# Quantised attention: the block-diagonal keys written head by head with a mask number per partition

## The diff under test

The two products per pair (one per group, 1536 elements per partition, the keys repeated by a zero step and multiplied by a full mask laid out in advance) become six multiplications by one number per partition, one per head: each reads the pair's 512 key elements of both groups as they lie and writes 32 runs of 16 elements, a run per image and group, 96 elements apart. The number is 1 on the head's partitions and 0 elsewhere. The semaphore counts rise from 2 to 6 per pair (`HG` is 6). The full mask is still written by ScalarE in the stage before, but no longer read.

```diff
                 def keys(n):
                     dve.wait_ge(k5, n + 1)
                     wait(dve, s_ps5, n - 1)
-                    shape = [EH, 2 * IPT, HG, S]
-                    for g in range(2):
-                        nc.vector.tensor_tensor(
-                            kbd16[:, n % 2, g, :, :].rearrange("p b (m j) -> p b m j", m=HG),
-                            k16[:, n % 2, g, :].rearrange("p (b j) -> p b j", j=S).unsqueeze(2).broadcast_to(shape),
-                            kmask16[:, :, :].unsqueeze(1).broadcast_to(shape), ALU.mult).then_inc(k_ready[n % 2], 1)
+                    images = k16[:, n % 2, :, :].rearrange("p g (b j) -> p (g b) j", j=S)
+                    for m in range(HG):
+                        to = kbd16[:, n % 2, :, :, m * S:(m + 1) * S].rearrange("p g b j -> p (g b) j")
+                        nc.vector.tensor_scalar(to, images, hmask[:, m:m + 1], None, ALU.mult)\
+                            .then_inc(k_ready[n % 2], 1)
...
-                    pe.wait_ge(k_ready[n % 2], 2 * (n // 2 + 1))
+                    pe.wait_ge(k_ready[n % 2], HG * (n // 2 + 1))
...
-                    wait(act, k_ready[n % 2], 2 * (n // 2))
+                    wait(act, k_ready[n % 2], HG * (n // 2))
```

## What the kernel has to compute

```python
qkv = fake_quant(x) @ fake_quant(w_qkv) + b_qkv
qkv = qkv.reshape(B, N, 3, H, hd).transpose(2, 0, 3, 1, 4)
q, k, v = (qkv[0], qkv[1], qkv[2])
attn = jnp.einsum('bhnd,bhmd->bhnm', fake_quant(q), fake_quant(k))   # the scores
attn = attn * scale
attn = fake_quant(jax.nn.softmax(attn, axis=-1))
out = jnp.einsum('bhnm,bhmd->bhnd', attn, fake_quant(v))
out = out.transpose(0, 2, 1, 3).reshape(B, N, C)
out = fake_quant(out) @ fake_quant(w_proj) + b_proj
```

## The kernel as it stood

| what | before |
|---|---|
| median of 3 runs | 775.66 us (774.94 to 776.75) |
| profiled execution | 775.14 us, span 772.9 us |
| VectorE busy over the span | 420.0 us (54%) |
| scores stage, 451.00 to 466.50 us: VectorE, ScalarE, TensorE busy | 15.22, 15.03, 3.33 us of 15.50 |
| last part of it, 466.50 to 475.00 us: VectorE, ScalarE, TensorE busy | 8.04, 1.39, 0.83 us of 8.50 |

### Its profile

How to read it: one execution, slowest core, us unless ns; L and a number is a source line. 1 busy time by engine, 2 the same in 40 slices (tenths; PEclk the granted TensorE clock), 3 DMA queues, 4 the chain that set the end, 5 groups by cost and what they waited for, 6 DMA issues and landing times. The chain is left out here.

```text
span 772.9 us, 14518 instructions
## 1 busy us (share of the span) xinstructions
PE 643.9 (83%) x4576; PEld 466.0 (60%) x4576; DVE 420.0 (54%) x1102; ACT 268.5 (35%) x653; POOL 177.7 (23%) x190
## 2 busy tenths in 40 slices
PE   6699998949988999999928524587599999999991
PEld 6689997937854555555513213474267777777771
DVE  0156664158737566565666899687643444444440
ACT  0123333315731111111128794552033434444440
POOL 3021211040003000000034252000325444554432
PEclk9799998558968999999965555555899999999997
DMA  9733221255002000000000053888122233322323
GB/s 291 144 95 102 78 80 28 61 113 64 2 1 32 1 1 0 1 0 1 0 1 1 7 50 28 198 247 293 38 39 43 45 49 50 48 43 48 50 22 97
DMA packets 93958, 48.12 MB, mean 62 GB/s; under 512 B 68037, under 2 KB 86630, under 8 KB 93862
## 3 DMA queue, kind: packets, MB, share of 16 engines
q1 hardware_dynamic: 80498, 33.52, 18.5%
q0 software_dynamic: 10048, 11.51, 8.6%
q10 hardware_dynamic: 3348, 2.28, 1.2%
HBM read 35.52 MB, written 13.31 MB: 63 GB/s over the span
## 5 line engine op out<-in xcount | busy, mean ns | idle before, releaser
L1866 POOL DMA_INDIRECT sums_of<-xn,token_i x39 | 61.8, 1584 | 100.1 <-ACT xn L1844 94.7
L1775 PE MATMUL bank<-weights,big 128*128 x468 | 82.7, 327 | 1.4 <-ACT big L1835 1.4
L1027 DVE SCALAR_TENSOR_TENSOR h<-bank,comb,h 128x192 f32<-128x192 f32 x144 | 50.3, 411 | 59.0 <-PE bank L943 58.9
L1775 PEld LDWEIGHTS bank<-weights,big 128*128 128x128 f32 x468 | 75.1, 190 | 2.2 <-issue 2.2
L930 PE MATMUL bank<-xnT,weights 128*128 128x512 f32 x144 | 70.3, 612 | 0.5 <-PEq L488 0.5
L971 ACT ACTIVATE qks<-bank 128x512 f32<-128x512 f32 x36 | 21.5, 598 | 133.9 <-PE bank L934 130.2
L943 PEld LDWEIGHTS bank<-weights,qks 128*128 128x128 f32 x288 | 46.8, 193 | 30.6 <-issue 16.3
L943 PE MATMUL bank<-weights,qks 128*128 128x192 f32 x288 | 57.6, 344 | 4.2 <-DVE qks L1018 3.6
L1750 PE MATMUL bank<-qks,big 128*128 x156 | 57.0, 488 | 0.8 <-ACT big L1821 0.7
L1859 POOL DMA_INDIRECT xnT<-x_rows,token_i x39 | 38.2, 980 | 74.4 <-DVE token_i L1625 62.8
L1835 ACT ACTIVATE big<-bank,b1c 128x128 f32<-128x128 f32 x117 | 34.5, 365 | 46.7 <-PE bank L1764 46.7
(11 more groups left out here) (292 smaller groups left out, 1194.9 us busy)
## 6 DMA issues: line engine op xcount, KB each, us to landing
xload<-in_x SPq DMA_DIRECT2D x16, 384.0 KB, 3.2
weights<-in_L_ffn_W SPq DMA_DIRECT2D x8, 576.0 KB, 7.4
big<-in_L_tok_proj_weight SPq DMA_DIRECT2D x4, 576.0 KB, 8.0
qks<-in_L_ffn_W SPq DMA_DIRECT2D x4, 576.0 KB, 5.3
qks<-in_L_ffn_W SPq DMA_DIRECT2D x12, 192.0 KB, 5.8
v_scratch<-vt POOLq DMA_DIRECT2D x32, 48.0 KB, 2.1
pos_scratch<-big SPq DMA_DIRECT2D x8, 192.0 KB, 1.9
xload<-pos_scratch SPq DMA_DIRECT2D x8, 192.0 KB, 2.7
```

Source lines behind the costliest of these rows:

```text
L1027: nc.vector.scalar_tensor_tensor(tile, bank[6 + k // 2][:, (k % 2) * E:(k % 2 + 1) * E], comb[:, ds(blk * TPB + k, 1), e:e + 1].rearrange( ...
L1775: mm = nc.tensor.matmul(bank[6 + u][:, 0:E], hiddenT[:, u, c * P:(c + 1) * P], w2_all[:, ds(expert, 1), c, :].rearrange("p a n -> p (a n)" ...
L1866: pool.indirect_dma_start(out=sums_of, out_offset=bass.IndirectOffsetOnAxis(ap=token_i[:, t:t + 1], axis=0), in_=xn[:, t % 2, :], in_offse ...
```

## Expected

VectorE was taken to bound the evenly running scores stage. Six multiplications at 1.57 us instead of two products at 1.74 save 0.17 us a pair, five times: 0.85 us less, near 774.8 us, range 772.8 to 777.5.

## On the chip

Change in run time: -0.47%.

| what | before | after |
|---|---|---|
| first measurement, medians | 776.5 us (6 executions, 774.94 to 778.12) | 771.66 us (6 executions, 770.92 to 774.32) |
| its ratio | | 0.9953, 95% interval 0.9937 to 0.9969: 2.4 to 4.9 us less |
| second measurement, medians | 774.7 us (25 executions, 772.79 to 777.58) | 772.49 us (10 executions, 771.02 to 773.72) |
| its ratio | | 0.9978, 95% interval 0.9963 to 0.9993: 0.5 to 2.9 us less |
| profiled execution, and its span | 775.14 us, 772.9 us | 774.32 us, 772.4 us |

The change is faster, by some 2 to 4 us (1.7 and 3.6 by the two ratios); the two intervals overlap between 2.4 and 2.9 us. Of the 2.6 us by which the two differences of medians differ, 1.8 lie in the kernel before, which is the same program both times. The profiled execution of the change was the slowest of its first six, so the two pages understate the difference.

A forecast was written before the change was run, and what follows sets the result against it.

The forecast's parts named there:

- 0.85 us less, near 774.8 us: Whole kernel: 0.17 us saved per pair in the scores stage, counted five times, giving 774.8 us.
- the 25% on faster by over 0.2%: Whole kernel: chance 0.25 of faster by over 0.2%, beside 0.57 within 0.2% and 0.18 slower by over 0.2%.
- VectorE bounds the stage, ScalarE's 3.42 us would be next: Scores stage, once even: pairs start 3.98 us apart on VectorE, while ScalarE's own beat is 3.42 us.
- 16-bit operands on both sides halve the time of an element again, to 0.26 ns, and a number per partition costs 212 ns fixed: 345 ns each: Spreading on VectorE: 512 elements take 133 ns at 0.26 ns each, plus 212 ns fixed; six multiplications of about 345 ns.
- the pace stays at 0.52 ns: Rival, spreading on VectorE: six multiplications take 2.37 us, 0.63 more a pair; kernel 779.4 us; no separate chance given.
- The multiplications start 0.26 us apart, because the number's extra 60 ns does not overlap: Spreading on VectorE: six multiplications of about 345 ns, starting 0.26 us apart, take 1.57 us in place of 1.74.
- the rival that it overlaps and a pair gains 0.5 us: Spreading on VectorE: the number's extra 60 ns overlaps the instruction before; kernel 773.1 us; no separate chance given.
- 0.17 us a pair, five times: 0.85 us: Scores stage: 1.57 us replaces 1.74 a pair, counted almost whole for the last four pairs and once at the end.

## Looking back

### Why the prediction was right in its price and short in its total

The forecast was 774.8 us, 0.85 less than before, with a range of 772.8 to 777.5 and 57% on a change within 0.2%. Measured were 771.66 us against 776.5, and 772.49 against 774.7 in a second measurement with more executions: ratios of 0.9953 (0.9937 to 0.9969) and 0.9978 (0.9963 to 0.9993). The direction was right, and the forecast was short. Both medians lie below the range; taken as ratios to the 775.66 us it started from, the second is 774.0 us and inside it, the first 772.0 and below. What came, by both ratios, is the 25% on faster by over 0.2%. The step that failed is "0.85 us less, near 774.8 us" as the whole effect, because it counted only what the spreading does to its own stage: that was 0.61 us, and the change of places in VectorE's program brought some 0.8 more.

**What the change does, in the order of what is shown.** The outcome has no single cause. 1.4 us of it have a shown place; the rest is open.

- *The spreading itself: 0.61 us.* From the first rounding of values to the first division the stage fell from 36.99 to 36.38 us. Six multiplications hold VectorE for 1.63 us where two products held it for 1.74. With half of the heads left out in six of the eight pairs the stage fell by 2.54 us more and the kernel by 1.9 to 2.1, so the stage is worth about its time and not several times that.
- *Where VectorE's instructions lie: about 0.8 us.* The change adds 32 instructions to VectorE's program, so all later ones lie 32 places further on and are fetched at other times. Before, a fetch fell on the first gather of the expert layer, and from the gather's start to TensorE's first use of it took 3.42 us; after, 3.11 and 3.03 in two traces. The time outside the core's span fell from 2.30 to 1.83 us, and a fetch behind the last instruction is gone. That is some 0.35 and 0.46 us. The kernel before with 32 idle fills at the start of VectorE's program, and the old spreading, has both gains: 3.07 and 1.87 us, with the stage at 36.97. The change with 96 idle fills more, so that everything is 128 places from where it was, has lost both: 3.44 and 2.22 us. So the place decides, not the spreading. The gather's part reaches ScalarE's last operation: from the first rounding of values to there the kernel before takes 321.19 us, with the 32 fills 320.87; the change 320.24, with the 96 fills more 320.59. The medians are too coarse to show it: the 32 fills alone brought 0.63 us (774.56 to 773.93 us; ratio 0.9988, 0.9974 to 1.0002), and the change with 96 fills more took 770.40 us, less than the change; in its trace the stages ahead of the scores took some 5 us less, for a reason that is not shown.
- *Open.* 0.61 + 0.35 + 0.46 = 1.4 us, inside the second measurement's interval of 0.5 to 2.9 us less, short of the first's 2.4 to 4.9. Between the first rounding of values and ScalarE's last operation, where the first traces of both kernels differ by 0.95 us, the stage and the gather leave only 0.03. So the rest would lie ahead of that, in the last 13 us, or in executions that were not traced. It may lie in TensorE's granted clock, which differs between executions of one and the same program: in 25 executions of the kernel before it ran from 0.844 to 0.852, with spans from 775.2 to 770.5 us. In the first measurement five of six executions of the change had 0.849 or 0.850, in the second three of ten 0.850. And the kernel before itself was 1.8 us slower in the first measurement than in the second. Whether the change moves the clock's odds, or the first six were lucky, is not settled.

**Point by point.**

- *VectorE bounds the stage, ScalarE's 3.42 us would be next.* Held: pairs now start 3.85 us apart, and with half the heads VectorE waits for ScalarE.
- *16-bit operands on both sides halve the time of an element again, to 0.26 ns, and a number per partition costs 212 ns fixed: 345 ns each.* Held in the sum, at 343 ns; the split between elements and fixed part was not varied. The rival, that the pace stays at 0.52 ns and the kernel takes 779.4 us, is out. The Trainium skill (VectorE: DVE Perf Modes, What auto-detection actually checks) has four elements a cycle for such an operation against two for the product of two tensors; the trace agrees, with 0.26 ns an element (212 ns taken as fixed) against 0.52, although each output run is only 16 elements long.
- *The multiplications start 0.26 us apart, because the number's extra 60 ns does not overlap.* Held, at 0.27 us; the rival that it overlaps and a pair gains 0.5 us is out. Its 773.1 us lay nearer to the measured 772.49 than the forecast did, so the kernel's time alone would have pointed to the wrong mechanism.
- *0.17 us a pair, five times: 0.85 us.* A little large. Measured were 1.74 - 1.63 = 0.11 us a pair by the order of the engine, 0.13 by the distance of pairs, and 0.61 in all.
- *Nothing else moves.* This was not said, but the sum stood on it, and it is the step that failed. 32 more instructions in a stream change when later pieces of it are fetched, and that was worth some 0.8 us, against 0.61 of the spreading.

### What to carry to other kernels

Trading two large operations for six smaller ones at twice the pace is settled by the fixed cost: the same 3072 elements at 0.26 ns instead of 0.52 save 0.8 us of pure work a pair, and four more instructions with a dearer start left 0.11 us of it. When a change adds or drops instructions, compare it with the old kernel padded by as many idle ones ahead of everything; otherwise a gain of a tenth of a per cent, as the 0.8 us here, may be that of the place. And where single executions of one program differ by 5 us, ask the trace for the stage's own length before believing a median of six.

### What the runs showed of the hardware that was not expected

- A fetch of VectorE's instructions in the middle of a gather (it moves when idle fills are put into VectorE's program alone) goes with 0.3 to 0.4 us later data: 3.42 us in both traces of the kernel before and 3.44 in the change shifted by 128 places in all, 3.02 to 3.11 in the five traces in which they do not meet. The traces do not show by what path, and TensorE's wait is put down to the gather. The packets of this queue are 0.24 MB in 29, 8.3 KB each, and 128 instructions further on the places repeat.
- The time outside the core's span follows the same shift, 2.2 to 2.3 us or 1.8 to 1.9. The three traces with the longer time (the kernel before, twice, and the change shifted by 128 places) have a fetch of instructions 2.3 us behind their last instruction; the other five have none there. That the fetch costs the 0.46 us is not shown.
- With 96 fills of one element at the very start, while VectorE is idle, the second layer's scores began some 5 us earlier in the one trace taken, and TensorE's granted clock was 1.00 (2.4 GHz) from 171 to 178 us, where it was 0.50 (1.2 GHz) in the change. Whether the fills did it stays open: the change with half of the heads and 18 fills had 0.79 there.
